# Attention with a look-ahead maximum pass: score chunks dealt to steps by a new cost, and the exponentials of two heads in one ScalarE instruction

**Profile.** The page is one execution under the profiler, slowest core; times in us unless marked ns, Lnnn a source line. Parts: engine busy times, 40 slices in busy tenths (PEclk is TensorE's granted clock), DMA queues, the critical chain, the costliest instruction groups (busy, mean ns, idle before and its releaser), DMA issues.

```text
span 1332.5 us, 26463 instructions
## 1 busy us (share of the span) xinstructions
PE 1277.4 (96%) x7524; PEld 615.1 (46%) x7524; DVE 1105.0 (83%) x2677; ACT 810.4 (61%) x1761; POOL 306.4 (23%) x440
## 2 busy tenths in 40 slices
PE   6799999999998999999999999999999999999998
PEld 4577777777775332333333233333333333333237
DVE  7989998989887999698898788889879888888603
ACT  2454454444443766766776676676766667667782
POOL 4634344444441110210101111021010111111112
PEclk9999999999999999999999999999999999999999
DMA  7022221211111430160080052025008006100003
GB/s 224 12 53 48 61 60 37 60 27 34 36 37 25 56 45 2 19 81 3 2 99 2 3 68 33 2 35 66 2 3 99 2 2 81 21 2 2 1 1 126
DMA packets 74488, 52.40 MB, mean 39 GB/s; under 512 B 54398, under 2 KB 68502, under 8 KB 74350
## 3 DMA queue, kind: packets, MB, share of 16 engines
q1 hardware_dynamic: 74350, 50.69, 22.5%
HBM read 33.51 MB, written 16.78 MB: 38 GB/s over the span
## 4 chain that ended last, share of the span: by engine, by line
PE 82%; DVE 10%; issue 3%; ACT 2%; POOL 1%; DMA 0%; DVEq 0%; SPq 0%; ACTq 0%; POOLq 0%
PE bank L879 20%; PE bank L828 19%; PE bank L857 14%; PE bank L705 10%; PE bank L737 6%; PE bank L698 4%; DVE chunk_max L1276 2%; PE bank L955 2%; PE bank L690 2%; DVE bank L1281 2%; PE bank L731 1%; ACT arena L1102 1%; PE bank L845 1%; PE bank L760 1%; PE bank L836 1%
## 5 line engine op out<-in xcount | busy, mean ns | idle before, releaser
L1276 DVE TENSOR_REDUCE chunk_max<-bank 128x1 f32<-128x512 f32 x768 | 504.9, 685 | 74.3 <-PE bank L828 70.8
L828 PE MATMUL bank<-arena 99*128 99x512 bf16 (+3 forms) x1212 | 419.1, 353 | 16.4 <-DVE chunk_max L1276 4.8
L857 PE MATMUL bank<-arena 102*128 102x512 bf16 (+3 forms) x1280 | 397.2, 349 | 6.3 <-ACT arena L1102 3.9
L1102 ACT ACTIVATE arena<-bank 128x512 f32<-128x512 f32 (+1 forms) x640 | 317.5, 585 | 127.7 <-PE bank L857 126.7
L828 PEld LDWEIGHTS bank<-arena 99*128 99x128 bf16 x1212 | 114.5, 97 | 380.7 <-DVE chunk_max L1276 174.0
L1281 DVE CUSTOM_DVE_ANT_0 bank<-bank,mask_row 128x128 f32<-128x128 f32 (+3 forms) x512 | 249.4, 496 | 33.7 <-PE bank L828 31.3
L1102 ACT ACTIVATE w_rest<-bank 128x512 f32<-128x512 f32 (+1 forms) x320 | 128.8, 474 | 79.3 <-PE bank L857 77.1
L1102 ACT ACTIVATE w_gate_up<-bank 128x512 f32<-128x512 f32 (+1 forms) x320 | 141.8, 543 | 51.2 <-PE bank L857 50.8
L857 PEld LDWEIGHTS bank<-arena 102*128 102x128 bf16 x1280 | 123.0, 98 | 105.3 <-ACT arena L1102 19.5
L879 PE MATMUL bank<-arena 128*32 128x512 f32 (+1 forms) x1280 | 164.0, 584 | 0.2
L705 PE MATMUL bank<-w_gate_up,arena 128*128 128x512 f32 (+1 forms) x512 | 161.9, 460 | 0.0
(11 more groups left out here) (127 smaller groups left out, 1381.2 us busy)
## 6 DMA issues: line engine op xcount, KB each, us to landing
arena<-qk_scratch SPq DMA_DIRECT2D x84, 256.0 KB
qk_scratch<-arena SPq DMA_DIRECT2D x96, 128.0 KB, 2.2
out_dram<-x_all SPq DMA_DIRECT2D x8, 512.0 KB, 2.9
arena<-qk_scratch SPq DMA_DIRECT2D x48, 64.0 KB, 3.0
x_all<-in_L_attn_x_dram SPq DMA_DIRECT2D x1, 2304.0 KB, 14.2
x_all<-in_L_attn_x_dram SPq DMA_DIRECT2D x1, 1536.0 KB, 10.6
arena<-neg_rows SPq DMA_DIRECT2D x96, 4.0 KB
arena<-alibi_dram SPq DMA_DIRECT2D x8, 96.0 KB
```

Source lines behind the costliest of these rows:

```text
L828: nc.tensor.matmul(ring_ps[slot][:, 0:keys], q_t[i][0:ROWS_MAX, h, t * P:(t + 1) * P], k_t[i][0:ROWS_MAX, h, c * GROUP:c * GROUP + keys], ...
L857: last = nc.tensor.matmul(score_ps[h][:, off:GROUP], k_t[i][0:ROWS_EXP, h, kb * P:(kb + 1) * P], q_t[i][0:ROWS_EXP, h, g * GROUP + off:(g ...
L1102: nc.scalar.activation(probs[step % PROB_BUFFERS][:, h, off:GROUP], score_ps[h][:, off:GROUP], ACT.Exp).then_inc(exped, 1)
L1276: V.tensor_reduce(dst, scores[:, 0:keys], AX.X, ALU.max).then_inc(taken, 1)
```

**Starting point.**

| what | value |
|---|---|
| median of 3 runs | 1334.93 us (1333.69 to 1336.94) |
| profiled execution, its own time | 1334.24 us |
| span of the profile | 1332.5 us |
| TensorE (PE) busy | 1277.4 us, 96% |
| TensorE weight loads (PEld) | 615.1 us, 46% |
| VectorE (DVE) busy | 1105.0 us, 83% |
| ScalarE (ACT) busy | 810.4 us, 61% |
| GpSimd (POOL) busy | 306.4 us, 23% |
| PEclk, all 40 slices | 9 |

**Reference program.**

```python
xn = layernorm(x)
# attention: 16 heads of 16, T = 2048, LoRA projections
q, k, v = (lora(xn, W, A, B).reshape(B, T, 16, 16).transpose(0, 2, 1, 3) for each of q, k, v)
s = einsum("bhqd,bhkd->bhqk", q, k) / 4 + slopes * (i - j) + causal_mask
o = einsum("bhqk,bhkd->bhqd", softmax(s), v)
# feed-forward: both operands of each product quantised to FP4 in blocks of 16 and back
h = silu(fp4_linear(xn, w_gate)) * fp4_linear(xn, w_up)      # 704 hidden
return x + merge_heads(o) @ Wp.T + fp4_linear(h, w_down)
```

**Patch.** The plan gets a new cost: each item has a time on VectorE and one on TensorE, and the time of a step is that of the next step's scores, the previous step's values, a constant, and its items. Step 0 of a unit takes part in the dealing. The places of the items between the four heads' scores shift a little. The exponentials of heads 0 and 1, and of heads 2 and 3, whose score banks lie side by side, become one instruction each, which starts when both heads' scores are there, and a score matmul waits for the instruction that read both banks. The semaphore counts follow. In the first step of all, two heads' scores instead of three come ahead of the last feed-forward work.

```diff
--- before.py
+++ after.py
@@ -82,7 +82,6 @@
 FIRST_LEAD, LEAD = 76, 84
 EARLY_CHUNKS, EARLY_FROM, EARLY_PLACES = 68, 5, (1, 2, 3)
 NEG_LAG = 7
-AHEAD_COST = 1.05
 PROB_BUFFERS = 4
 LOAD_AFTER = ("neg", 0, 2)
 RING = 3
@@ -101,18 +100,34 @@
     return out + [("neg", *d) for _, *d in due]
 
 
+def vector_ns(kind, q):
+
+    if kind == "neg":
+        return 420
+    t, _, c, keys = CHUNKS[q]
+    return 70 + keys / 0.96 + (5 if c == t // TPG else 0)
+
+
+def tensor_ns(kind, q):
+
+    return 400 if kind == "neg" else 6 + CHUNKS[q][3] / 2.4
+
+
 def unit_plan(unit):
 
 
     first, last = unit == 0, unit == UNITS - 1
     own = [("max", 0, q) for q in range(FIRST_LEAD if first else LEAD, NCHUNK)]
     items = negs_after(own + ([] if last else [("max", 1, q) for q in range(LEAD)]))
-    cost = [(AHEAD_COST if ahead else 1.0) * (64 + (200 if kind == "neg" else CHUNKS[q][3])) for kind, ahead, q in items]
-    span = [GROUP - P * max(0, kb - TPG * g) + 64 for g, kb in STEPS]
-    steps = range(1, NSTEP)
-
-    heads_cost = 500
-    whole, work = sum(span[i] for i in steps), (sum(cost) + GROUPS * heads_cost) * (2.0 if last else 1.1 if first else 1.0)
+    cost = [vector_ns(kind, q) * (1.05 if ahead else 1.0) for kind, ahead, q in items]
+    fill = [tensor_ns(kind, q) for kind, _, q in items]
+    width = [GROUP - P * max(0, kb - TPG * g) for g, kb in STEPS]
+    span = [width[(i + 1) % NSTEP] * HPU / 2.4 + width[i - 1] * 4 / 2.4 + 240 for i in range(NSTEP)]
+    steps = range(0, NSTEP)
+
+    heads_cost, heads_fill = 700, 600
+    whole = sum(span[i] for i in steps) + sum(fill) + GROUPS * heads_fill
+    work = (sum(cost) + GROUPS * heads_cost) * (2.0 if last else 1.1 if first else 1.0)
     out, q, done, seen = [[] for _ in STEPS], 0, 0, 0
 
     turns = {LAST_STEP[g] + 3: ("heads", 0, g) for g in range(GROUPS - 1)}
@@ -123,9 +138,11 @@
         if i in turns:
             out[i].append(turns[i])
             done += heads_cost
+            seen += heads_fill
         while q < len(items) and (done * whole < seen * work or i == NSTEP - 1):
             out[i].append(items[q])
             done += cost[q]
+            seen += fill[q]
             q += 1
     for i, at in enumerate(out):
         for kind, ahead, what in at:
@@ -289,6 +306,7 @@
         down_ps, v_ps = bank[:, 6, 256:512], bank[:, 1, HIDDEN - 512:HIDDEN - 512 + E]
 
         ring_ps, score_ps, val_ps = [bank[:, b, :] for b in (2, 3, 7)], [bank[:, b, :] for b in (0, 1, 4, 5)], bank[:, 6, :]
+        score_pairs = [bank[:, b:b + 2, :] for b in (0, 4)]
 
 
         w_in = {w: sem(f"w_in_{w}") for w in w_names}
@@ -577,7 +595,7 @@
 
                 g, kb = STEPS[step]
                 off = P * (kb - TPG * g)
-                pool.wait_ge(exped, (n * NSTEP + step + 1) * HPU)
+                pool.wait_ge(exped, (n * NSTEP + step + 1) * 2)
                 carry_wait(n)
                 square = probs[step % PROB_BUFFERS][:, :, off:off + P]
                 nc.gpsimd.affine_select(out=square, in_=square, compare_op=ALU.is_ge, fill=0.0, base=0,
@@ -853,7 +871,7 @@
                     pe.wait_ge(neg_loaded[g], 48 * (n + 1))
                 if not isinstance(n, int) or n * NSTEP + step >= 1:
 
-                    pe.wait_ge(exped, (n * NSTEP + step - 1) * HPU + h + 1)
+                    pe.wait_ge(exped, (n * NSTEP + step - 1) * 2 + h // 2 + 1)
                 last = nc.tensor.matmul(score_ps[h][:, off:GROUP], k_t[i][0:ROWS_EXP, h, kb * P:(kb + 1) * P],
                                         q_t[i][0:ROWS_EXP, h, g * GROUP + off:(g + 1) * GROUP], start=True, stop=True)
                 last.then_inc(scored, 1)
@@ -874,7 +892,7 @@
 
                     pe.wait_ge(masked, n * NDIAG + DIAGONAL.index(step) + 1)
                 else:
-                    pe.wait_ge(exped, (n * NSTEP + step + 1) * HPU)
+                    pe.wait_ge(exped, (n * NSTEP + step + 1) * 2)
                 for h in range(HPU):
                     last = nc.tensor.matmul(val_ps[h * VW:(h + 1) * VW, off:GROUP], v_u[i][:, kb, h, :], probs[step % PROB_BUFFERS][:, h, off:GROUP],
                                             start=kb == 0, stop=kb == TPG * (g + 1) - 1, skip_group_check=True)
@@ -884,7 +902,7 @@
                 j = 0
                 for step, at in enumerate(plan):
 
-                    after = [len(at) * (h + 1) // (HPU + 1) for h in range(HPU)] + [len(at)]
+                    after = [(len(at) * (h + 1) + 2) // (HPU + 1) for h in range(HPU)] + [len(at)]
                     done = 0
                     for h in range(HPU + 1):
                         if h == HPU and step >= 1:
@@ -912,7 +930,7 @@
             pe.wait_ge(silu_done, TILES)
             pe.wait_ge(v_copied, TILES)
             pe.wait_ge(xq_copied, TILES)
-            for h in range(HPU - 1):
+            for h in range(HPU - 2):
                 scores(0, 0, 0, h)
 
             pe.wait_ge(h_step, (TILES - 1) * H_DVE + 1)
@@ -923,6 +941,7 @@
                 if ring == LEAD_DOWN:
 
                     pe.wait_ge(hq_copied, TILES)
+                    scores(0, 0, 0, HPU - 2)
                     scores(0, 0, 0, HPU - 1)
                 if ring >= LEAD_DOWN:
                     for c in range(2 * (ring - LEAD_DOWN), 2 * (ring - LEAD_DOWN) + 2):
@@ -956,7 +975,7 @@
                 last.then_inc(proj_done, 1)
 
 
-            pe.wait_ge(exped, UNITS * NSTEP * HPU)
+            pe.wait_ge(exped, UNITS * NSTEP * 2)
             for s in range(4):
                 turn_out(s, s % 2, s)
                 if s >= 1:
@@ -1097,9 +1116,9 @@
 
                 g, kb = STEPS[step]
                 off = P * max(0, kb - TPG * g)
-                for h in range(lo, hi):
-                    act.wait_ge(scored, (n * NSTEP + step) * HPU + h + 1)
-                    nc.scalar.activation(probs[step % PROB_BUFFERS][:, h, off:GROUP], score_ps[h][:, off:GROUP], ACT.Exp).then_inc(exped, 1)
+                for h in range(lo, hi, 2):
+                    act.wait_ge(scored, (n * NSTEP + step) * HPU + h + 2)
+                    nc.scalar.activation(probs[step % PROB_BUFFERS][:, h:h + 2, off:GROUP], score_pairs[h // 2][:, :, off:GROUP], ACT.Exp).then_inc(exped, 1)
 
             def copy_heads(n, g, plan):
 
@@ -1114,7 +1133,7 @@
             def unit(n, k, i, plan, before, following):
                 for step, (g, kb) in enumerate(STEPS):
                     if isinstance(n, int) and n == 0 and step == 0:
-                        exps(n, step, HPU - 1)
+                        exps(n, step, HPU - 2)
                     else:
                         exps(n, step)
                     if kb == 1 and g > 0:
@@ -1128,7 +1147,7 @@
                         values(k + 1 if i else k, 1 - i, step - 2)
 
 
-            exps(0, 0, 0, HPU - 1)
+            exps(0, 0, 0, HPU - 2)
             tile_step(TILES + 1, 1, 0, this=False, after=False, floor=False, ahead=False)
             act.wait_ge(v_copied, TILES)
             unit(0, 0, 0, PLAN_FIRST, None, True)
```

**Effect.** The edit saved 0.73% of the run time.

The changed kernel takes 1324.88 us (median of 4 runs, 1324.07 to 1326.19) against 1334.31 us for the kernel before (4 runs, one more than in the table above): a ratio of 0.9927, 95% interval 0.9909 to 0.9944. It is 9.4 us faster, inside the range that the prediction gave but less than half of the 21 us that it forecast. The profiled execution took 1324.55 us.

The account below looks back on a forecast made before the run. The prediction took TensorE and VectorE to bound each other in attention. From 1334.9 us it subtracted 21 us for the new dealing and nothing for the joined exponentials, giving 1314 us, range 1292 to 1335 us.

Parts of the forecast that it names:

- the range that the prediction gave: Whole kernel: 1292 to 1335 us; faster by over 0.3% with 0.77, within 0.3% 0.10, slower 0.13.
- the 21 us that it forecast: Attention stage: the new dealing returns a little more than a quarter of 75 us lost, 3 us in each of seven units.
- TensorE and VectorE bind each other: Attention stage: VectorE waits 65.8 us in 500 for score chunks, and TensorE waits for VectorE elsewhere.
- some steps have too many chunks for VectorE and others none: Attention units: no chunks in a unit's first step, too many around the narrow diagonal steps; no separate size given.
- even dealing would give back 3 us in a unit: Attention units: weighing steps by next scores, previous values and chunks, step 0 included, recovers 3 us of some 10 lost.
- 111 us for a unit: Attention head group: its real time, read from negated maxima coming 18 times in 500 us, against about 101 us unhindered.
- 3 us in each of seven units: Attention stage: the gain counted for the new dealing, 21 us in all.
- the joined exponentials can be counted as nothing: ScalarE in attention: they remove fixed cost off the path, since TensorE waited on it only 3.8 us in 500; counted 0.
- The row that it rested on: Profile of the attention stage: TensorE waited for ScalarE only 3.8 us in 500, taken as ScalarE being off the path.
- The way to the other side that the prediction named: Narrow attention steps: joined exponentials start late and free two banks late, 0.15 us in each of 128, 19 us; slower 0.13.

**Why the prediction was right about the dealing and counted too little beside it.**

**The main cause.** Dealing the score chunks to the steps by the time that each engine needs, step 0 included, makes the kernel 1.3% faster by itself: with one exponential per head and the old places of the chunks within a step it took 1318.3 us, a ratio of 0.9870 (0.9846 to 0.9895). A middle unit (one of the six of eight between the first and the last) that nothing disturbed took 105.0 us instead of 109.1. The change as a whole gave 0.73% (1324.9 us, ratio 0.9927, 0.9909 to 0.9944), because what came with the dealing costs time, above all the joined exponentials: by themselves they made the kernel 0.54% slower.

**Where the gain came from: right.** The prediction said that TensorE and VectorE bind each other, that some steps have too many chunks for VectorE and others none, and that even dealing would give back 3 us in a unit. An undisturbed middle unit gained 3.7 us in the changed kernel, and the dealing by itself gave 17.6 us (14.6 with the new places within a step) where 21 were forecast for it. The prediction read 111 us for a unit from how often the maxima come; an undisturbed one took 109.1. The steps show where the gain lies. In an undisturbed middle unit, with the keys whose maxima are dealt to the step and the time from the value matmuls issued in the step before to its own:

| step of the plan (group, key block) | before: keys, us | after: keys, us |
|---|---|---|
| 0 (0, 0) | 0, 1.85 | 1664, 2.13 |
| 3 (0, 3) | 512, 1.97 | 2048, 2.58 |
| 4 (1, 0) | 2432, 2.60 | 1152, 2.20 |
| 5 (1, 1) | 2176, 3.38 | 2304 and a "neg", 2.81 |
| 24 (3, 0) | 1920, 3.14 | 1152, 2.27 |
| 36 (3, 12) | 2176, 3.26 | 1664, 2.63 |
| 39 (3, 15) | 512, 1.97 | 1536, 2.19 |

The steps of the table that had few chunks or none (0, and 3 and 39, each the last of a query group) got 1024 to 1664 keys more and grew by 0.2 to 0.6 us. Those that VectorE held up were relieved of 500 to 1300 keys and shrank by 0.4 to 0.9 us, and step 5, with as many as before, lost the backlog of step 4.

**That it gives 3 us in each of seven units: the sum was mis-sized at both ends.** The prediction left out that the first and the last unit have plans of their own. The first, where up to 9 items fall into a step, gained 0.1 us. The last lost 3.6 us (87.9 to 91.5): its plan still runs ahead by the factor 2.0, but the new weights count the time of the chunks as well, and that factor now puts up to 7 items into a step where at most 5 were, so that steps took up to 4.2 us while the last 24 had no chunk. The new dealing by itself costs 1.6 us of this (89.5 us), the joined exponentials the rest. With the old plan in the last unit alone it took 90.6 us, as the new places then made TensorE wait 1.9 us for one "neg" (the transposes of the negated maxima) ahead of the values.

**That the joined exponentials can be counted as nothing: wrong, the step that failed.** The reasoning was that they leave TensorE's path alone because ScalarE was idle 0.95 us per wide step. The row that it rested on, 3.8 us in 500 of TensorE waiting for ScalarE, was misread as well: those two waits are the stops at the loop's jumps, told below. The reasoning holds inside the middle units with the new dealing: 105.4 us with the joined exponentials, 105.5 without. But joined exponentials alone, with the old dealing, made the kernel slower, 1343.5 us, a ratio of 1.0054 (1.0037 to 1.0071): 7.2 us where nothing was counted. That is about what is missing between the 17.6 us of the dealing by itself and the 9.4 us of the whole change. They save little, 2.06 to 1.94 us for four heads, and hold the banks of two heads until both are read. In steps without chunks the scores of the third head then waited 0.32 to 0.56 us, where before only the fourth had waited, 0.25 us. In the last unit, where steps without chunks take TensorE as short a time as ScalarE, that shows: every other step took 2.20 instead of 1.97 us, 1.2 us in all with the old dealing and 2.0 with the new one. With the old dealing, whose step 0 has no chunks, undisturbed middle units lost 0.25 us there too. By my estimate from these figures such steps explain at most 3 of the 7.2 us. In the trace of joined exponentials alone another 3.5 us lie around the loop's two jumps and 3.8 us before the first value matmul, and both places differ by about 3 us between executions of the same code, so where the rest is lost is open. With the dealing alone in its new places the kernel was at a ratio of 0.9895 (0.9879 to 0.9912), with the joined exponentials beside it at 0.9927 (0.9909 to 0.9944); these two intervals touch.

**What the prediction did not have at all: the jumps of the loop.** The middle units run in a loop of two units, and at each of its two jumps back TensorE stood still for 1.7 to 3.3 us, and VectorE for 2.4 us where TensorE's loop was written out and only its own stop was left to see. All but one of TensorE's stops were followed by 3.4 or 6.8 us with its granted clock at half (1.2 instead of 2.4 GHz), after which it rose again. In the trace before, all this cost 4.7 us, with one drop of 3.4 us; in that of the changed kernel it cost 10.7 us. These 6 us are the difference of two executions and not shown to be the change's: a variant with the same code in the middle units cost 7.3 us, and the dealing alone 8.6. That the loop is the cause is shown: with its body written out three times on four engines the stops and the drops in the middle were gone, the first five middle units took 104.4 us each (the sixth, which ends beside the last plan, 105.3), and the kernel took 1309.9 us, a ratio of 0.9812 (0.9783 to 0.9840). With only TensorE's loop written out the time did not change (ratio 0.9914, 0.9898 to 0.9931), as VectorE's own stop of 2.4 us then came in the step behind.

The page "Runtime: NRT & Kernel Launch" of the Trainium skill, section "Instruction fetch mechanics", says that a taken branch whose target lies outside the pages that the engine holds makes it wait for the fetch of that page. The traces agree: the stops come at the jumps only and vanish when the code runs straight on, and in the changed kernel a DMA queue of instructions moved three packets within the 6 us around the first jump, and none there once TensorE's loop was written out. The page "Advanced Engine Details and Errata" of the Trainium skill, section "Control Flow Timing", puts a compare-and-branch at about 108 ns. The stops of 2.3 and 2.9 us in the changed kernel were over twenty times that, so by that figure the branch itself is not what takes the time.

**The way to the other side that the prediction named** was a cost of 0.15 us in each of the 128 narrow steps from the joined exponentials, 19 us, for which it gave 1350 us (added to 1334.9 they make 1354). The direction of that cost was right and its place was not: narrow steps with the same chunks took the same time (steps 37 to 39: 2.15, 1.93 and 2.19 us in either kernel with the new dealing), and the cost that the traces place lay in the steps without chunks.

**What to carry to other kernels.**

When two engines bind each other through a short ring, cost a plan in each engine's own time for what really runs in the step (here the next scores and the previous values), and give the first and the last round their own factors again when the weights change. Fewer instructions on an engine that has idle time in the average step bought nothing here, and a joined instruction cost where the steps were shortest, because it freed its inputs late. When the profile puts a long wait down to an engine only once or twice in hundreds of microseconds, look where it falls before reading it as that engine's load. Look for stops at the jumps of a loop before tuning inside it: here writing the loop out was worth more than the whole change.

**What the runs showed of the hardware.**

- Joining two 128x512 exponentials across two neighbouring PSUM banks saved 0.06 us per pair: four heads went from 2.06 to 1.94 us. The 606 ns that the rows give a separate one mislead, because rows of instructions back to back overlap.
- At the jump back of a long loop TensorE stood still for 1.7 to 3.3 us. VectorE had a stop of its own of 2.4 us, with nothing to wait for, and ScalarE began 1.9 us behind the first scores in the kernel before, where 0.4 us is usual in the steps without chunks. A stop of GpSimd was not seen.
- TensorE's granted clock fell to half for 3.4 or 6.8 us behind 13 of the 14 places where the loop jumps back, in the seven traces in which some engine still has it, and behind none where it was written out on four engines. In two traces it also fell for 3.4 us in the last unit, behind a wait of 1.9 us.
- The queue of instructions that the writing out of TensorE's loop changed moved 70 packets of 16 KB with the loop and 59 with it written out, and up to three of them within 6 us of a jump.
- Whatever else the loop does cost about 1 us in a unit of 105 (104.4 us against 105.4), outside the jumps. What it is was not tried.
